# Never-taken, announced branches and one detour in TensorE's instruction stream of a graph network kernel

## What was changed

TensorE's program alone changes. The nine warm-up matmuls become four, a wait for x, two in a stub that is reached by a jump and left by another, and three after a first branch. The stub lies behind the first chunk of q; the code ahead of it jumps over it. Thirteen compare-and-branch instructions on a register that holds 0 (taken if it is below 0, so never) stand between blocks of the stream. Each names as its other target the block two further on. For each, a hint is placed at the start of the block before it (for the first, in the stub). Two plain jumps to the next block, `part(13)` and `part(14)`, give blocks names. No matmul is added or dropped.

```diff
@@ -53,9 +53,10 @@
 IN_FLIGHT = 3
 
 
-WARM_UP = 9
+WARM_UP = (4, 2, 3)
 KEEP_BUSY = (5, 4)
 ROWS = N + 1
+CUTS = 13
 
 
 def gnn_kernel(nc, x, weights, bias_t, bias_rows, b1_row, edge_cols, edge_w, edge_rows, type_w, out):
@@ -689,6 +690,33 @@
             def mm(o, l, r, start, stop, shared=False):
                 return pe.matmul(o, l, r, start=start, stop=stop, skip_group_check=shared)
 
+            never = pe.alloc_register("never")
+            pe.reg_mov(never, 0)
+            ahead = []
+
+            def announce():
+
+                ahead.append(pe.mark_branch_hint_location())
+
+            def at(name):
+
+                nc.switch_bb(f"pe_{name}", parent=nc.cur_bb.parent)
+
+            def cut(n):
+
+                branch = pe.br_lt(never, 0, on_true=f"pe_part{n + 2}", on_false=f"pe_part{n}")
+                if n:
+                    branch.branch_hint(ahead[n - 1])
+                at(f"part{n}")
+                if n + 1 < CUTS:
+                    announce()
+                return branch
+
+            def part(n):
+
+                pe.br(f"pe_part{n}")
+                at(f"part{n}")
+
             def wait_split(c, tile):
 
                 pe.wait_ge(lo_done, TPC * split_index(c) + tile + 1)
@@ -701,7 +729,7 @@
                 zh, zl = parts_of[z]
                 return [(zh, hi), (zh, lo), (zl, hi)]
 
-            def weights_stay(name, ci, z):
+            def weights_stay(name, ci, z, between=None):
 
                 c = (name, ci)
                 wait_raw(pe, c)
@@ -719,10 +747,14 @@
 
                 if ci < CPL - 1:
                     for t in range(TPC):
+                        if t and between:
+                            between()
                         for ot in range(KT):
                             last = columns_of(ot, t)
                 else:
                     for ot in range(KT):
+                        if ot == KT // 2 and between:
+                            between()
                         for t in range(TPC):
                             last = columns_of(ot, t)
                         if ot == KT // 2 - 1:
@@ -770,7 +802,12 @@
                 return last
 
             pe.wait_ge(consts, 5)
-            keep_busy(WARM_UP)
+            keep_busy(WARM_UP[0])
+            pe.wait_ge(ev("x_in"), 16)
+            pe.br("pe_detour")
+            at("back")
+            first = cut(0)
+            keep_busy(WARM_UP[2])
 
             pe.wait_ge(ev("all_ones"), 1)
             pe.wait_ge(ev("inverse_diag"), 1)
@@ -788,6 +825,12 @@
 
             pe.wait_ge(ev("h_t"), 1)
             weights_stay("q", 0, h_t)
+            pe.br("pe_second")
+            at("detour")
+            keep_busy(WARM_UP[1])
+            first.branch_hint(pe.mark_branch_hint_location())
+            pe.br("pe_back")
+            at("second")
 
             pe.wait_ge(ev("h_t"), 4)
             pe.wait_ge(ev("coef"), 1)
@@ -796,10 +839,14 @@
                 last = mm(ps[:, 5 + b, :], coef[:], erow[:, b * HALF:(b + 1) * HALF], True, True)
             last.then_inc(ev("cells"), 1)
             weights_stay("q", 1, h_t)
-            for ci in range(2, CPL):
+            cut(1)
+            for ci in (2, 3):
                 weights_stay("q", ci, h_t)
-            for ci in range(CPL):
+            for ci in (0, 2):
+                cut(2 + ci // 2)
                 weights_stay("k", ci, h_t)
+                weights_stay("k", ci + 1, h_t)
+            cut(4)
 
             pe.wait_ge(ev("counted"), EC)
             pe.wait_ge(ev("edge_rows"), 4)
@@ -810,16 +857,17 @@
 
             pe.wait_ge(ev("q_t"), 2)
             weights_stay("iq", 0, q_t)
-            for ci in range(1, CPL):
-                weights_stay("iq", ci, q_t)
+            weights_stay("iq", 1, q_t, lambda: cut(5))
+            weights_stay("iq", 2, q_t)
+            weights_stay("iq", 3, q_t, lambda: cut(6))
 
             pe.wait_ge(ev("k_t"), 2)
-            for ci in range(2):
-                weights_stay("ik", ci, k_t)
+            weights_stay("ik", 0, k_t)
+            weights_stay("ik", 1, k_t, lambda: cut(7))
             pe.wait_ge(ev("present"), 1)
             pe.transpose(ps[0:N, 5, 2 * N:3 * N], cnt[:, 0, :], ident[0:N, 0:N]).then_inc(ev("cnt_tr"), 1)
-            for ci in range(2, CPL):
-                weights_stay("ik", ci, k_t)
+            weights_stay("ik", 2, k_t)
+            weights_stay("ik", 3, k_t, lambda: cut(8))
 
             pe.wait_ge(ev("iq_t"), 2)
             weights_stay("v", 0, h_t)
@@ -835,8 +883,11 @@
                         last = mm(ps[0:N, 4 + 2 * pair + odd, k * N:(k + 1) * N], q2t[r, kt, :], k2t[r, kt, :], True, True)
                         if k == 3:
                             last.then_inc(ev("scores"), 1)
-            for ci in range(1, CPL):
+            cut(9)
+            for ci in (1, 2):
                 weights_stay("v", ci, h_t)
+            cut(10)
+            weights_stay("v", 3, h_t)
 
             def transpose_probs(banks):
                 for b in banks:
@@ -858,15 +909,16 @@
 
             pe.wait_ge(ev("v_t"), 1)
             pe.wait_ge(ev("adjacency"), 2)
-            for ci in range(2):
-                weights_stay("iv", ci, k_t)
+            weights_stay("iv", 0, k_t)
+            cut(11)
+            weights_stay("iv", 1, k_t)
             transpose_probs(range(3))
             pe.wait_ge(ev("thirds"), 1)
             mm(ps[0:DH + 1, 7, 4 * N:5 * N], thirds[:], a2t[:], True, True)
             transpose_probs((3,))
             pe.wait_ge(ev("v_t"), 2)
-            for ci in range(2, CPL):
-                weights_stay("iv", ci, k_t)
+            weights_stay("iv", 2, k_t, lambda: cut(12))
+            weights_stay("iv", 3, k_t)
 
             def transpose_v2(blocks):
                 pe.wait_ge(ev("probs_t"), 4)
@@ -901,6 +953,7 @@
             pe.wait_ge(ev("a2_sum"), 1)
             transpose_v2(range(4))
             attention(range(4))
+            part(13)
             residual_layer("o", "attn", ev("attn_l"), ev("o_part"))
 
             def edge_weights(chunks):
@@ -911,6 +964,7 @@
                                   c == 0 and i == 0, c == EC - 1 and i == 2)
                 return last
 
+            part(14)
             pe.wait_ge(ev("b_lo"), 1)
             pe.wait_ge(ev("stats1"), 1)
             into_parts(pick_b[:, 0, :], b_parts, (0,)).then_inc(ev("l1b_mm"), 1)
```

## The program it belongs to

```python
h = jnp.maximum(_layernorm(x, axis=-1), 0.0)
q = h @ wq.T + bq;  k = h @ wk.T + bk;  v = h @ wv.T + bv
q2 = (q @ wiq.T + biq).reshape(N, H, D).transpose(1, 0, 2)   # k2, v2 likewise
scores = jnp.einsum('hnd,hmd->hnm', q2, k2) * scale + mask[None]
out = jnp.einsum('hnm,hmd->hnd', jax.nn.softmax(scores, axis=-1), v2)
x = x + out.transpose(1, 0, 2).reshape(N, OUT_F) @ wo.T + bo
...
x = x + (h @ W.T + bias)     # L1: W is 1024 x 1024 with 1536 edge weights added in
x = x + aggregate(h @ W.T + b)                 # L2: dense 1024 x 1024
x = x + gcn(relu(gcn(h, W1, b1)), W2, b2)      # L3: 1024 to 256 to 1024
```

## The kernel as it stood

| | |
|---|---|
| median of 3 runs | 129.08 us (128.34 to 130.07) |
| profiled execution | 129.27 us, its span 127.5 us |
| TensorE busy | 119.0 us, 93% of the span, 2001 matmuls and 2001 weight loads recorded |
| chain that ended last, TensorE's share | 87% |
| DMA busy | nine tenths or more in slices 2 to 19 of 40, 36.82 MB in all |
| instruction transfers | queue q8: 15 packets, 0.25 MB; queue q14: 3 packets, 0.02 MB |
| granted clock of TensorE | 0.996 |

### One profiled run, no edit

The page is one execution under the profiler, slowest core; times in us unless marked ns, Lnnn a source line. Parts: engine busy times, 40 slices in busy tenths (PEclk is TensorE's granted clock), DMA queues, the critical chain, the costliest instruction groups (busy, mean ns, idle before and its releaser), DMA issues.

```text
span 127.5 us, 4452 instructions
## 1 busy us (share of the span) xinstructions
PE 119.0 (93%) x2001; PEld 109.7 (86%) x2001; DVE 71.7 (56%) x150; ACT 47.7 (37%) x92; POOL 24.6 (19%) x55
## 2 busy tenths in 40 slices
PE   3989999968997999999999999999999999999990
PEld 3887999968997999998998999988798888788970
DVE  2679987901400111354923019789937799967741
ACT  4184900000000000800890339589942598007110
POOL 5008799900283000000072000000000000000000
PEclk9999999999999999999999999999999999999998
DMA  4999999999999999999889998999990000000004
GB/s 119 389 394 408 414 424 391 419 410 406 416 424 409 416 396 401 414 378 378 324 308 383 352 373 301 324 383 424 424 396 23 0 0 0 5 0 0 0 0 123
DMA packets 5852, 36.82 MB, mean 289 GB/s; under 512 B 1181, under 2 KB 1278, under 8 KB 1482
## 3 DMA queue, kind: packets, MB, share of 16 engines
q1 hardware_dynamic: 5138, 36.38, 72.1%
q10 hardware_dynamic: 696, 0.17, 0.7%
HBM read 36.15 MB, written 0.39 MB: 287 GB/s over the span
## 4 chain that ended last, share of the span: by engine, by line
PE 87%; DVE 4%; DMA 3%; issue 3%; ACT 1%; DVEq 0%
PE ps L690 85%; DMA xa<-x 3%; DVE stats L493 2%; PE ps L845 1%; DVE u L660 1%; PE ps L876 1%; DVE mv L497 1%; DVE xa L684 0%; DVE h_t L525 0%; PE ps L829 0%; DVE a_s L664 0%; DVE a_s L520 0%; ACT k_t L383 0%; ACT set_a_hi L361 0%; ACT w96t L431 0%
## 5 line engine op out<-in xcount | busy, mean ns | idle before, releaser
L690 PE MATMUL ps<-h_t,raw 128*64 128x96 f32 x768 | 32.9, 247 | 1.5 <-issue 1.4
L690 PEld LDWEIGHTS ps<-h_t,raw 128*64 128x64 f32 x768 | 32.0, 137 | 2.4 <-issue 2.0
L690 PE MATMUL ps<-k_t,raw 128*64 128x96 f32 x512 | 22.5, 247 | 0.2 <-issue 0.2
L469 DVE TENSOR_TENSOR w_lo<-raw,w_hi 128x2048 fp32r<-128x2048 f32 (+1 forms) x11 | 22.4, 2089 | 0.0
L690 PEld LDWEIGHTS ps<-k_t,raw 128*64 128x64 f32 x512 | 21.7, 137 | 0.7 <-issue 0.4
L354 ACT ACTIVATE w_hi<-raw 128x2048 fp32r<-128x2048 f32 x10 | 18.7, 1908 | 7.4 <-DMA raw<-weights 7.4
L395 ACT ACTIVATE dsq<-deg 96x2 f32<-96x2 f32 x1 | 0.2, 204 | 34.9 <-DVE deg L586 34.9
L690 PE MATMUL ps<-q_t,raw 128*64 128x96 f32 x256 | 11.2, 247 | 0.7 <-issue 0.7
L690 PEld LDWEIGHTS ps<-q_t,raw 128*64 128x64 f32 x256 | 10.8, 137 | 1.0 <-issue 0.9
L690 PE MATMUL ps<-w_hi,set_b_hi 128*96 128x256 f32 (+1 forms) x32 | 8.8, 314 | 0.0
L690 PE MATMUL ps<-ident 128*128 128x128 f32 x36 | 6.7, 356 | 2.1 <-POOL digit L272 2.1
(11 more groups left out here) (157 smaller groups left out, 154.3 us busy)
## 6 DMA issues: line engine op xcount, KB each, us to landing
raw<-weights SPq DMA_DIRECT2D x34, 1024.0 KB, 7.4
xa<-x SPq DMA_DIRECT2D x1, 384.0 KB, 3.4
out<-xa SPq DMA_DIRECT2D x1, 288.0 KB, 2.6
out<-xa ACTq DMA_DIRECT2D x1, 96.0 KB, 2.1
xa<-bias_rows SPq DMA_DIRECT2D x2, 16.0 KB
bt<-bias_t ACTq DMA_DIRECT2D x1, 24.0 KB, 11.6
ecol_i<-edge_cols ACTq DMA_DIRECT2D x1, 18.0 KB, 3.4
arena<-edge_rows ACTq DMA_DIRECT2D x1, 12.0 KB
```

Source lines behind the costliest of these rows:

```text
L469: dve.tensor_tensor(w_lo[:, i % SPLIT_RING, s], raw[:, raw_slot(c), s], w_hi[:, i % SPLIT_RING, s].bitcast(f32), ALU.subtract)\
L690: return pe.matmul(o, l, r, start=start, stop=stop, skip_group_check=shared)
```

## Forecast, written ahead of the run

TensorE was taken to stay the chain: 129.1 - 1.9 (gaps) + 0.6 (branches) + 0.2 (jumps) = 128.0 us, set to 127.6 us since earlier runs' spread might be longer gaps; range 125.6 to 131.0 us.

## Timing with the edit

Slower: a run takes 3.8% more time than it did.

The changed kernel takes 134.04 us (133.29 to 136.74, 4 runs) beside 128.83 us (128.34 to 130.07, 4 runs) for the kernel before: a ratio of 1.0379, 95% interval 1.0293 to 1.0466. The profiled execution took 133.29 us, its span 131.6 us, 4.1 us longer than before.

A forecast was written before the change was run, and what follows sets the result against it.

The forecast's parts named there:

- The forecast's way to a slower kernel: In TensorE's stream: announced untaken branch displaces following code; thirteen refetches of 0.67 us, 8.7 us, about 137 us; chance 0.18.
- the three gaps: TensorE's idle gaps at 29 to 69 us: the change takes most away, -1.9 us, all carried to the end.
- the branches' own cost: In TensorE's stream: each register branch costs one matmul slot of 43 ns, 14 of them +0.6 us.
- the jumps at the start: In TensorE's warm-up: no room before a_s is ready, so both jumps go on the chain, +0.2 us together.

## Looking back

### Why the prediction was wrong

The forecast was 127.6 us, in a range of 125.6 to 131.0 us; the kernel took 134.04 us, beside 128.83 us before.

**The main cause.** Each of the thirteen never-taken branches is announced one block earlier by a hint, and names a block in the second 16 KB unit of instructions behind the branch's own. With such hints TensorE comes to a stand at the start of a unit (5.23 to 5.26 us in three kernels) and goes on 1.29 to 1.44 us after the end of a transfer. I read this as a unit that is missing and is fetched only on demand, while the DMA queues are full of weights (a DMA share of 1.05). The jump behind q's first chunk is reached at 9.96 us, the transfer starts at 13.55 us, and work goes on at 16.20 us: 5.26 us in which TensorE stands still, and 1.84 us more with its clock at 0.50 for 6.8 us from 13.9 us on. With the same hints and branches naming a block one unit nearer the wait was gone and the kernel took 129.12 us, a ratio of 1.0002; with no branches and hints but the whole detour it took 128.84 us, a ratio of 1.0011. With the hints but without the detour the wait stayed (5.23 us, one unit later) and the kernel took 133.24 us. That the named unit is brought in place of the one next in order is a reading. It fits the wait at the second unit in that run; it doesn't explain why the first unit, which the jump waits for in the changed kernel, went missing.

**The step that failed.** The forecast took 1.9 us off the gaps because the transfer of announced code can start earlier than in plain order, and put nothing for what that transfer takes the place of. No row of before showed the earlier start; the runs do. With branches naming the block two ahead the transfers start 6.3 to 8.7 us ahead of use, beside 2.2 to 2.6 us in plain order and 2.4 to 2.6 us with the next block named; the first starts at 8.64 us, beside 13.67 us before and 14.86 us without the hint in the stub. The runs also show 5.26 us of waiting for a missing unit and 1.84 us of lower clock in that place. The forecast's way to a slower kernel named just this, that an announced branch displaces the code that follows in order, but priced it as thirteen refetches of 0.67 us (8.7 us) and gave slower by over 2% a chance of 0.18. In the changed kernel there is one wait, not thirteen. By the same reading, from the first miss on the unit that a hint passes over has already been brought by the hint before. The price of one was in reach of the page before: DMA nine tenths busy from the second slice on, and gaps of up to 1.42 us where the transfers came in plain order, one unit ahead. A transfer asked for only at the moment of need would have been late by a whole unit's running time more: an estimated 5.5 us, from 128 passes at 43 ns.

**Right in kind: the three gaps.** The kernel before stands still for 1.42, 0.67 and 0.24 us with nothing named as the reason. These gaps were read as waits for instructions and expected to shrink by 1.9 us. The trace bears the reading out: a 16 KB transfer ends 1.44, 1.44 and 1.26 us before TensorE goes on behind them. They vanish, and 2.85 us come back in their stretches. The stall alone might be thought to do this, since weights move more calmly behind it (GB/s falls to 161 in 20.7 to 24.0 us). But the transfers of instructions also start 6.3 to 8.7 us ahead of use, where they started 2.2 to 2.6 us ahead, and a transfer and the lag behind it took 2.2 to 2.6 us in the gaps. By these times the longer lead is enough by itself to end them. Whether calmer traffic alone would have been wasn't measured: every run with the longer lead had the stall as well.

**Wrong: the branches' own cost.** 0.6 us was charged, 43 ns for each of 14 (the trace has thirteen, of 68 to 98 ns in TensorE's sequencer, and as many hints of 31 to 50 ns; the two plain jumps to the next block left no record). The iq product, with two branches in it, runs 256 passes in 10.61 us, 41 ns each, where the same product before took 11.50 us with its gap. Nothing of a branch shows among the matmuls: by the times in the trace some 35 instructions were still queued before TensorE when its sequencer was at a branch.

**Wrong: the jumps at the start.** 0.2 us was put on the chain for the jump to the two warm-up matmuls in the stub and the jump back, an estimate with no row behind it. They take 0.19 and 0.35 us in the sequencer. The first chunk of q starts at 8.08 us before and after. The matmul on a_s does start 0.15 us later (6.87 for 6.72 us), but ScalarE starts its next step at 7.38 us, as before at 7.39 us.

**The clock.** No term stood for it. TensorE's mean granted clock was 0.996 in the kernel before; TensorE stood still from 10.94 us, the clock fell at 13.9 us, and it came back at 20.7 us, 4.5 us after work had resumed. It was at 0.50 for 6.8 us in the kernel without the detour too (20.2 to 27.0 us, behind the wait of 5.23 us), and for 3.4 us in the one without the hint in the stub (from 23.4 us, behind 5.26 us). The only levels in these traces are 0.50 and 1.00.

**The order in which instructions come.** The kernel before makes 15 transfers of 16 KB on q8, and its gaps stand 512 and 1280 instructions apart. The taken jump over the stub took 0.29 us with no branches and hints, ahead of that run's first transfer on q8 (13.44 us). The same jump with the hints took 6.06 us, with 5.26 us of idle time, and work went on 1.43 us after the end of a transfer: its target, as I read it, had gone missing. Where the transfers fall and what they cost depends on what the announced branches name: with the next block or the one after it the kernel took 129.12 or 134.04 us.

**Still open.** Why the hint in the stub made the unit behind q's first chunk go missing, isn't settled: without that hint the jump into it took 0.34 us at 11.14 us, ahead of that run's first transfer on q8 (14.86 us). Nor are the two waits, of 2.95 and 4.15 us, that appeared when stub and jump were moved eight instructions forward (132.43 to 138.29 us in four runs). Nor is it shown that the full DMA queues are why the transfer started 3.6 us after the jump was reached. And it wasn't tried to gain the lead without the miss.

### What to carry to other kernels

A hint for code two blocks ahead didn't simply make transfers start earlier here (8.64 us for the first, beside 14.86 us without the hint in the stub); it brought a wait with it (5.26 us). Name only code in the unit behind the branch's own, which made no hole here (129.12 us). With targets further on, count on a wait like those here (5.23 to 5.26 us in three kernels, 2.95 and 4.15 us in a fourth); placing that wait where the DMA queues are empty and the engine idle anyway may make it cheaper, which wasn't tried. Where gaps for which the profile names no reason stand at multiples of 256 instructions and end a little behind an instruction transfer (1.26 to 1.44 us here), waits for instructions are the reading that held here. The price of the missing unit here was 5.32 us, close to a whole unit's running time (an estimated 5.5 us, from 128 passes at 43 ns), plus 1.84 us at the clock of 0.50 that followed the standstill.

### What the hardware showed that was not expected

- A unit of instructions could be used 1.26 to 1.44 us after its transfer had ended in the three gaps of the kernel before, and 1.43 us after it in the hole of the changed one.
- A never-taken branch on a register (68 to 98 ns in TensorE's sequencer) cost TensorE nothing visible among matmuls of 43 ns, nor did a taken jump over the stub in the five runs in which it didn't wait (0.21 to 0.34 us in its sequencer, covered by queued matmuls).
- A hint in the stub, for a branch that names the block two ahead, brought a transfer at 8.64 us (8.27 us with the stub moved forward). With that hint in line and no detour the first transfer started at 13.87 us, with the hint taken out at 14.86 us, and with the next block named at 13.43 us.
- Behind the last hint the changed kernel made no transfer of instructions on q8 from 82.64 to 98.36 us, where the kernel before made them at 85.25 and 95.93 us. I read this as the lead of one unit being used up there.
